# Expert stage: the transpose of tile n+2 is placed ahead of the up-projection of tile n+1

## What was changed

In TensorE's list the transpose of tile n+2 moves from behind the up-projection of n+1 to ahead of it, in the loop and in the last three tiles. In ScalarE's list the copy of that transpose moves from behind silu to the front of the tile, ahead of the copy of w3. The wait that w3's slot is free moves into `w3_copy` with the same bound, and `xs_T` gets a wait of its own that `psX` has been copied, since no up-projection stands between two transposes at the start any more.

```diff
--- before.py
+++ after.py
@@ -485,6 +485,8 @@
                 nc.scalar.copy(ys[:, r], psY).then_inc(s["y_ready"], 1)
 
             def w3_copy(n, r):
+                if n >= TRING:
+                    act.wait_ge(s["u_ps"], n - TRING + 1)
                 e = act.value_load(tile_e[0:1, bass.ds(n, 1)], min_val=0, max_val=E - 1)
                 nc.scalar.copy(w3_t[:, r], w3_sb[:, bass.ds(e, 1), :].rearrange("c o i -> c (o i)")).then_inc(s["w3_ready"], 1)
 
@@ -504,22 +506,19 @@
             def three_tiles(it):
                 for r in range(TRING):
                     n = it * TRING + r
-                    if not first(n):
-                        act.wait_ge(s["u_ps"], n)
+                    xsT_copy(n + 2, (r + 2) % TRING)
                     w3_copy(n + 2, (r + 2) % TRING)
                     silu(n + 1, (r + 1) % TRING)
-                    xsT_copy(n + 2, (r + 2) % TRING)
                     y_copy(n, r, it)
 
             for it in range(rounds):
                 three_tiles(it)
-            act.wait_ge(s["u_ps"], rounds * TRING)
-            w3_copy(NTILE - 1, 2)
             for r in range(TRING):
+                if r < TRING - 2:
+                    xsT_copy(rounds * TRING + r + 2, r + 2)
+                    w3_copy(rounds * TRING + r + 2, r + 2)
                 if r < TRING - 1:
                     silu(rounds * TRING + r + 1, r + 1)
-                if r < TRING - 2:
-                    xsT_copy(rounds * TRING + r + 2, r + 2)
                 y_copy(rounds * TRING + r, r, rounds)
 
             for i in range(4):
@@ -1274,6 +1273,8 @@
             def xs_T(n, r, turn, done="xsT_ps"):
 
                 pe.wait_ge(gathered[r], 16 * (turn + 1))
+                if n >= 1:
+                    pe.wait_ge(s["xsT_ready"], n)
                 nc.tensor.transpose(psX, xs[:, r], ident[:]).then_inc(s[done], 1)
 
             def up(m, r):
@@ -1297,25 +1298,24 @@
                 last.then_inc(s["y_ps"], 1)
 
             xs_T(0, 0, 0, "xsT_first")
-            pe.wait_ge(s["xsT_ready"], 1)
             xs_T(1, 1, 0)
             up(0, 0)
 
             def three_tiles(it):
                 for r in range(TRING):
                     n = it * TRING + r
+                    xs_T(n + 2, (r + 2) % TRING, it + (r + 2) // TRING)
                     up(n + 1, (r + 1) % TRING)
-                    xs_T(n + 2, (r + 2) % TRING, it + (r + 2) // TRING)
                     down(n, r)
 
             for it in range(rounds):
                 three_tiles(it)
             for r in range(TRING):
                 n = rounds * TRING + r
+                if r < TRING - 2:
+                    xs_T(n + 2, r + 2, rounds)
                 if r < TRING - 1:
                     up(n + 1, r + 1)
-                if r < TRING - 2:
-                    xs_T(n + 2, r + 2, rounds)
                 down(n, r)
```

## What the kernel has to compute

```python
h = layernorm(x) * (1 + ca) + sa
x = x + ga * attention(h)                    # 16 heads, window 128
h = layernorm(x) * (1 + cb) + sb
logits = h @ gate                            # (8, 256, 8)
routing_weights, selected = top_k(logits, 2)
tok_w = softmax(routing_weights) spread over the experts
g = einsum('bsh,ehi->ebsi', h, w1)           # E=8, h=128, i=512
u = einsum('bsh,ehi->ebsi', h, w3)
eo = einsum('ebsi,eih->ebsh', silu(g) * u, w2)
x = x + gb * einsum('ebsh,bse->bsh', eo, tok_w)
```

## Where the time went without the edit

| | before |
|---|---|
| median of 3 runs | 350.71 us (350.32 to 351.25) |
| the profiled execution, its own time | 351.73 us |
| its span in the profile | 350.0 us |
| TensorE busy over the span | 278.9 us (80%) |
| ScalarE / VectorE / GpSimd busy | 185.2 / 227.7 / 180.7 us |
| the up-projection, line 1285, in the chain that ended last | 14% + 7% of the span |
| the down-projection, line 1295, in that chain | 10% |
| the transpose, line 1277, in that chain | 1% |

### Profiler output for the unedited kernel

How to read it: one execution, slowest core, us unless ns; L and a number is a source line. 1 busy time by engine, 2 the same in 40 slices (tenths; PEclk the granted TensorE clock), 3 DMA queues, 4 the chain that set the end, 5 groups by cost and what they waited for, 6 DMA issues and landing times. The chain is left out here.

```text
span 350.0 us, 6883 instructions
## 1 busy us (share of the span) xinstructions
PE 278.9 (80%) x2281; PEld 205.2 (59%) x2281; DVE 227.7 (65%) x573; ACT 185.2 (53%) x406; POOL 180.7 (52%) x269
## 2 busy tenths in 40 slices
PE   3538899999998999999754155999999999999300
PEld 2224354555554555555324134999999999999200
DVE  5638888788889799887336893555554455554064
ACT  7422376767676767667720014455566655555150
POOL 4300136355657466656750026477777777775221
PEclk9999699999999999999995555999999999999855
DMA  3622241463728273400000001011111111112282
GB/s 93 156 64 67 66 116 44 104 203 72 244 63 260 63 243 71 112 0 18 5 14 16 15 0 39 15 55 45 48 51 50 47 46 54 47 46 39 66 228 90
DMA packets 36243, 26.89 MB, mean 77 GB/s; under 512 B 4088, under 2 KB 31752, under 8 KB 36208
## 3 DMA queue, kind: packets, MB, share of 16 engines
q1 hardware_dynamic: 33232, 20.88, 21.8%
q0 software_dynamic: 2496, 5.12, 5.7%
q10 hardware_dynamic: 480, 0.47, 0.5%
HBM read 15.41 MB, written 4.67 MB: 57 GB/s over the span
## 5 line engine op out<-in xcount | busy, mean ns | idle before, releaser
L807 DVE TENSOR_REDUCE negm<-psA 128x4 f32<-128x1024 f32 x64 | 78.1, 1223 | 17.5 <-PE psA L1129 16.5
L419 ACT ACTIVATE probs<-psB 128x512 f32<-128x512 f32 x128 | 71.2, 594 | 22.4 <-PE psB L1151 21.9
L577 POOL TENSOR_SCALAR_AFFINE_SELECT probs<-probs 128x512 f32<-128x512 f32 x64 | 39.1, 635 | 43.6 <-ACT probs L419 43.5
L688 POOL DMA_INDIRECT y_d<-kd,sca_idx x39 | 45.3, 1161 | 23.0 <-ACT kd L485 23.0
L1285 PE MATMUL psA<-kd,probs 128*128 128x128 f32 x416 | 53.1, 284 | 0.0
L1126 PE MATMUL psA<-kd,qs 96*128 96x512 bf16 x128 | 48.8, 404 | 5.3 <-DMA qs<-parts 4.5
L1285 PEld LDWEIGHTS psA<-kd,probs 128*128 128x128 f32 x416 | 51.1, 201 | 0.0
L683 POOL DMA_INDIRECT kd<-h_d,gat_idx x39 | 38.2, 980 | 18.5 <-PE psO L1277 9.7
L1151 PE MATMUL psB<-qs,kd 98*128 98x256 bf16 x256 | 45.5, 276 | 1.5 <-ACT probs L419 1.2
L1295 PE MATMUL psM<-probs,kd 128*128 128x128 f32 x312 | 41.3, 275 | 0.4 <-ACT kd L485 0.4
L1295 PEld LDWEIGHTS psM<-probs,kd 128*128 128x128 f32 x312 | 37.9, 192 | 0.6 <-DVE kd L1018 0.6
(11 more groups left out here) (185 smaller groups left out, 402.4 us busy)
## 6 DMA issues: line engine op xcount, KB each, us to landing
w_sb<-in_L_ffn_experts_w_dram SPq DMA_DIRECT2D x12, 512.0 KB, 4.8
qs<-parts SPq DMA_DIRECT2D x48, 64.0 KB
kd<-parts SPq DMA_DIRECT2D x96, 32.0 KB
mod_sb<-mod_d SPq DMA_DIRECT2D x8, 320.0 KB, 5.1
probs<-y_d SPq DMA_DIRECT2D x8, 256.0 KB, 4.9
h_d<-h SPq DMA_DIRECT2D x8, 128.0 KB, 2.0
out_dram<-probs SPq DMA_DIRECT2D x4, 256.0 KB, 2.3
x_sb<-in_L_attn_x_dram SPq DMA_DIRECT2D x1, 640.0 KB, 9.4
```

The source lines that it names most:

```text
L419: nc.scalar.activation(probs[:, kt, n % PRING], psB[:, kt, :].rearrange("p (h q) -> p h q", h=H2), ACT.Exp).then_inc(s["exped"], 1)
L577: nc.gpsimd.affine_select(out=u, in_=u, compare_op=ALU.is_ge, fill=0.0, base=0, pattern=[[0, 2 * H2], [-sign, P]], channel_multiplier=sign ...
L688: pool.indirect_dma_start(y_d, bass.IndirectOffsetOnAxis(ap=sca_idx[:, n:n + 1], axis=0), ys[:, r], None).then_inc(scattered[r], 16)
L807: nc.vector.tensor_reduce(negm[:, b % 2, :, :, j], psA[:, n % 2].rearrange("p q (h k) -> p q h k", h=H2), AX.X, ALU.max, negate=True).then ...
```

## Forecast, written ahead of the run

TensorE was taken to bound the expert stage, so reordering its matmuls gains nothing: 350.71 us, plus about 0.2 us for a rare late gather, gives 350.9 us, range 350.1 to 352.3 us.

## Timing with the edit

New time over old: 1.0042, so close to no change.

| | before | after |
|---|---|---|
| median of 34 runs each | 350.76 us (349.10 to 353.13) | 352.32 us (350.59 to 354.74) |
| ratio, with its 95% interval | | 1.0042 (1.0026 to 1.0057) |
| the profiled execution, its own time | 351.73 us | 353.28 us |
| its span | 350.0 us | 351.5 us |
| first gather issued | 210.45 us | 211.16 us |

The change makes the kernel slower by 0.42%, about 1.5 us (the medians are 1.56 us apart). The two profiled executions differ by 1.55 us as well, but 0.7 us of that lies ahead of the first gather, in code that the change doesn't touch; that is scatter between executions, for in the seven traces of this case the first gather is issued anywhere from 209.5 to 211.2 us.

What follows compares the result with a forecast made beforehand.

Steps and rivals of the forecast that it cites:

- TensorE bounds the stage: Expert-stage tile loop: TensorE busy all of 250 to 275 us, 2.79 us a tile; permuting 25 matmuls gains nothing.
- ScalarE has room for an earlier copy of the transpose: ScalarE in the tile loop: 14.85 us busy in 25, silu and gated product end before the down-projection; no stall expected.
- the gather is what loses its slack: Gather in the tile loop: 3.2 us from issue to use in place of 5.0 us, its transpose coming 1.79 us earlier.
- most gathers would still arrive in time: Gathers in the tile loop: median landing 2.6 us, longest 4.0 us; few long ones cost up to 0.8 us each, about 0.2 us.
- the likeliest case, within 0.3%: Whole kernel: time stays within 0.3% of the kernel before, chance 0.75.
- The case that the prediction feared: Transposes: a third of 39 tiles wait 0.3 us or more, later scatters and gathers slip; about 355 us; slower had chance 0.18.

## Looking back

### Why the prediction was right in its cause and short in its size

The measured change is +0.42% (352.32 us against 350.76 us), and its main cause is that TensorE now waits for late gathers of mostly padded tiles. With the transpose ahead of the up-projection, a gather has about 3.2 us from its issue to its use instead of 5.0 us; in the profile after, TensorE waited for four of them, which landed after 3.3 to 3.9 us, and 35 tiles of the loop took 1.0 us longer. With one more buffer and every gather issued a tile earlier, and the new order kept, the kernel came back to a ratio of 0.9986 (0.9966 to 1.0005), and the 35 tiles to the 97.62 us of before, though the gathers took as long to land as ever.

- That TensorE bounds the stage, so that another order of its 25 matmuls a tile can gain nothing: right. It is busy in all of 250 to 275 us before and after, and a tile takes 2.79 us in both where no gather is late.
- That ScalarE has room for an earlier copy of the transpose, with silu done 2.4 us and the gated product 3.1 us behind the start of the tile's transpose: right. In the trace after it is 2.2 and 3.0 us (tile at 275.57 us), and the down-projection comes at 4.7 us. With TensorE's part of the change alone the ratio was 1.0055 (1.0031 to 1.0079), no better than with ScalarE's part as well.
- That the gather is what loses its slack, 3.2 us in place of 5.0 us: right. With each gather issued one tile period later, the new order took 402.9 us and the old one 364.0 us.
- That most gathers would still arrive in time and the late ones would be rare, "about 0.2 us": this is the term that was mis-sized. The loop lost 1.0 us in the profile, and the medians are 1.6 us apart, so the time, 352.32 us, lies right at the upper end of the range of 350.1 to 352.3 us (0.02 us past it as written), and the likeliest case, within 0.3%, didn't come. The prediction doesn't say what its upper end was worked out from, so that the range reaches this far is in part luck. The step took a median (2.6 us) and a maximum (4.0 us) and guessed how many lay between them. The landings of the single gathers were in the trace of before: 3.7, 3.3, 3.5, 4.0 and 3.5 us for tiles 27, 31, 36, 37 and 38. Five over 3.2 us, and the same five in each of the six traces with this padding, give 0.5 + 0.1 + 0.3 + 0.8 + 0.3 = 2.0 us if each excess is paid in full. The case that the prediction feared, a third of the 39 tiles waiting, didn't come: four waited.
- Each excess isn't paid in full. A wait puts off TensorE's need for the tiles behind it, while their gathers have been issued already or still go out at the old time: behind tile 27's wait, tiles 28 and 29 had 3.50 us from issue to transpose, and only tile 30 had 3.24 us again. So late neighbours share one delay. The gather of tile 38 landed after 3.8 us and cost nothing, since the waits for 36 and 37 had stretched its time to 3.90 us; the three together cost 0.71 us, about what tile 37's alone lay over 3.2 us.
- Why these tiles are late, which the prediction didn't ask: 111 to 128 of their 128 slots are empty, and empty slots all gather row 0. With the empty slots spread over 128 rows, the changed kernel had no landing over 3.1 us in the loop and a ratio of 0.9998 (0.9972 to 1.0024).

The Trainium skill, "DMA: Bandwidth & Descriptors", in the section on the anatomy of one DMA, puts a DMA from GpSimd at about 2.0 us plus its bytes over 436 GB/s. For the 64 KB of a gather that makes an estimate of 2.15 us; the trace has 2.6 us at the median, and the measurement decides. By such a price no gather would have been late.

### What to carry to other kernels

Where the bounding engine is full, a new order of its own work can only move slack, so look at what each moved instruction waits for, and compare the new slack with every single landing of that DMA, not with its median and maximum. A late landing costs what it lies over the slack, and late ones in a row cost about what the worst of them does (0.71 us for the last three here). Landings that repeat tile by tile are data: padding that points at one row makes a slow gather, and spreading it costs one small operation. If such a consumer must come early, issue its DMA one ring slot earlier; one more buffer of 64 KB was enough here. Either repair only won back what the new order had lost (ratios 0.9986 and 0.9998 to the kernel before, both intervals hold 1); neither was run with the old order.

### What the runs showed of the hardware

- A gather of 128 rows of 512 bytes landed after 2.4 to 2.6 us as a rule when its rows differ (now and then after 2.7 to 3.8 us in the loop) and after 3.3 to 4.0 us (once 4.6 us) when 111 to 128 of them are the same row. With 60 or 62 equal rows it was 2.8 to 3.3 us (once 3.5 us), so it grows with their number.
- The row on HBM access latency in the section "Latency and other measured facts" of "DMA: Bandwidth & Descriptors" in the Trainium skill gives 0.2 us on average and 2 us at high load; no run here measures the latency of one access. The load of this core's own DMA doesn't tell the two cases apart: from 222 to 320 us it moved 47 GB/s in the kernel after and 48 GB/s with the padding spread. What in the memory makes repeated reads of one row slow is not shown.
- A wait of TensorE of 2.54 us for a gather was followed by a granted clock of 0.50 (1.2 GHz) for part of the next tiles, when it was working again. The length of one wait doesn't decide it: in the same run the clock fell to 0.50 behind a wait of 1.92 us (up to 242.56 us) and stayed at 1.00 behind one of 1.91 us (up to 251.91 us) and one of 2.91 us (up to 227.21 us). Waits of 0.2 to 1.5 us, in the old order with late gathers, left it at 1.00. In the run with late gathers and the new order the lower clock took some 10 us, by the estimate from its mean.
